# Layer 1 attention of a four-layer gated kernel: score products on two 64-row tiles, maxima turned by VectorE, and waits between layer 0's scatters

**Profiler page.** One profiled execution on the slowest core, in us unless ns is written; L12 is line 12 of the kernel. 1 busy time (PEld: TensorE's weight loads), 2 busy tenths in 40 slices (PEclk: granted clock), 3 DMA queues, 4 the chain that ended last, 5 costly groups with the idle time before them and its releaser, 6 DMA issues. The chain is left out here.

```text
span 1936.1 us, 35976 instructions
## 1 busy us (share of the span) xinstructions
PE 1708.7 (88%) x12221; PEld 1178.9 (61%) x12221; DVE 1329.8 (69%) x4195; ACT 942.6 (49%) x2227; POOL 789.5 (41%) x957
## 2 busy tenths in 40 slices
PE   6889988989988898899796777688999999988998
PEld 2444443647756777777684555455777777766445
DVE  8888873634466887878647888864567677666446
ACT  2666664213424777777544555334444444443352
POOL 3333321176746566664515554220143433333350
PEclk7999999999997999999897999799999999999998
DMA  4444420139853433342214533009000000030857
GB/s 111 100 126 97 104 56 29 67 124 357 306 139 79 87 92 86 83 88 63 85 36 112 161 100 78 17 32 329 1 33 22 33 10 2 13 98 20 261 193 307
DMA packets 180437, 200.41 MB, mean 104 GB/s; under 512 B 86500, under 2 KB 150129, under 8 KB 176928
## 3 DMA queue, kind: packets, MB, share of 16 engines
q1 hardware_dynamic: 161920, 155.92, 29.4%
q0 software_dynamic: 15168, 41.54, 6.0%
q10 hardware_dynamic: 3168, 0.66, 0.2%
HBM read 131.88 MB, written 75.44 MB: 107 GB/s over the span
## 5 line engine op out<-in xcount | busy, mean ns | idle before, releaser
L539 DVE TENSOR_REDUCE sbuf<-psum 128x2 f32<-128x512 f32 x256 | 164.9, 686 | 34.0 <-PE psum L352 33.0
L190 POOL TENSOR_TENSOR sbuf<-sbuf 128x1 f32<-128x1 f32 x128 | 73.3, 574 | 271.8 <-DVE sbuf L182 271.5
L2013 ACT ACTIVATE sbuf<-psum 128x512 f32<-128x512 f32 x256 | 138.1, 592 | 67.8 <-PE psum L1764 66.4
L3829 ACT ACTIVATE sbuf<-psum,sbuf 128x128 f32<-128x128 f32 x256 | 113.6, 455 | 88.9 <-DVE sbuf L3641 88.8
L681 ACT ACTIVATE sbuf<-psum 128x1024 f32<-128x1024 f32 x128 | 130.3, 1020 | 37.2 <-PE psum L374 29.7
L3921 POOL DMA_INDIRECT l_slot_inputs<-sbuf x96 | 97.1, 1011 | 100.0 <-DVE sbuf L3712 75.1
L3466 PE MATMUL psum<-sbuf 128*128 128x256 f32 x512 | 123.5, 384 | 4.9 <-DVE sbuf L3659 4.9
L3392 PE MATMUL psum<-sbuf 128*128 128x256 f32 x512 | 116.3, 380 | 0.8 <-ACT sbuf L3793 0.8
L352 PE MATMUL psum<-sbuf 112*128 112x256 bf16 x512 | 104.2, 288 | 12.6 <-DVE sbuf L539 7.7
L1889 DVE CUSTOM_DVE_ANT_0 sbuf<-psum,sbuf 128x128 f32<-128x128 f32 x512 | 112.6, 285 | 0.6 <-PE psum L1743 0.5
L3392 PEld LDWEIGHTS psum<-sbuf 128*128 128x128 f32 x512 | 96.7, 191 | 20.6 <-issue 9.0
(11 more groups left out here) (436 smaller groups left out, 4482.5 us busy)
## 6 DMA issues: line engine op xcount, KB each, us to landing
l_pair_outputs<-sbuf SPq DMA_DIRECT2D x24, 512.0 KB, 6.9
sbuf<-in_l_gu_pairs SPq DMA_DIRECT2D x32, 384.0 KB, 6.5
sbuf<-l_pair_outputs SPq DMA_DIRECT2D x16, 768.0 KB, 14.8
sbuf<-l_q_parts SPq DMA_DIRECT2D x16, 384.0 KB
l_q_parts<-sbuf SPq DMA_DIRECT2D x64, 96.0 KB, 2.2
sbuf<-l_q_parts SPq DMA_DIRECT2D x32, 192.0 KB
l_k_parts<-sbuf SPq DMA_DIRECT2D x64, 96.0 KB, 2.2
sbuf<-l_k_parts SPq DMA_DIRECT2D x32, 192.0 KB
```

The costliest lines, as they stand in the source:

```text
L539: dve.tensor_reduce(top3[:, 2 * hp:2 * hp + 2, c], score_bank[v % 2].rearrange("p (j t) -> p j t", j=2), AXX, ALU.max, negate=True).then_i ...
L2013: act.activation(e_t[i % 4][:, h * BANK:(h + 1) * BANK], turn_bank[:, h * BANK:(h + 1) * BANK], ACT.Exp).then_inc(*exped.up())
L3829: last = act.activation(e_t[u % 3][:, j * P:(j + 1) * P], score_bank[:, j * P:(j + 1) * P], ACT.Exp, bias=mt[:, j:j + 1], scale=rq[:, lo + ...
```

**Timings so far.**

- median of 3 executions: 1947.18 us (1935.4 to 1957.03)
- profiled execution, its own time: 1937.46 us
- profiled execution, span: 1936.1 us
- PE busy: 1708.7 us (88%)
- PE weight loads busy: 1178.9 us (61%)
- DVE busy: 1329.8 us (69%)
- ACT busy: 942.6 us (49%)
- POOL busy: 789.5 us (41%)
- mean granted TensorE clock: 0.952
- layer 1 score products: first at 595.2 us, last at 930.1 us
- layer 0 scatters: first at 387.4 us, last at 427.3 us

**Computes.**

```python
# layer 1 attention: hidden_states = layernorm(x), adapter = ctx_2048
q = split_heads(hidden_states @ Wq, q_len)
k = split_heads(hidden_states @ Wk, q_len)
v = split_heads(hidden_states @ Wv, q_len)
q = q * cos + _rotate_half(q) * sin
k = k * cos + _rotate_half(k) * sin
scores = jnp.einsum('bhqd,bhkd->bhqk', q, k) * inv_sqrt_d
scores = scores + attention_mask
scores = jnp.maximum(scores, jnp.finfo(scores.dtype).min)
w = jax.nn.softmax(scores.astype(jnp.float32), axis=-1)
attn_output = jnp.einsum('bhqk,bhkd->bhqd', w, v)
a_k = split_heads(adapter @ Wk, adapter_len)
a_v = split_heads(adapter @ Wv, adapter_len)
a_scores = jnp.einsum('bhqd,bhkd->bhqk', q, a_k) * inv_sqrt_d
a_scores = jnp.tanh(gate) * jax.nn.softmax(a_scores, axis=-1)
attn_output = attn_output + jnp.einsum('bhqk,bhkd->bhqd', a_scores, a_v)
return attn_output.transpose(0, 2, 1, 3).reshape(bsz, q_len, hid) @ Wo
```

**Change tried.** In layer 1, the columns of the query and key weights are ordered so that the heads fall into two sets of 16. Each stack holds the 48 rows of one set from partition 0 and those of the other from partition 64, with 16 heads in the free dimension where there were 32. Every score product takes 48 rows (51 where the maxima are subtracted) of one 64-row tile, and the two tiles alternate and write to different banks. `pe_adapter_turned` waits once for both halves of its bank where it waited for each. A stack is loaded by 6 DMAs of half the size where there were 3. The maxima are turned by VectorE, in blocks of 32 by 32, so that they lie on 128 partitions; ScalarE and GpSimd split them there, and SyncE sends them with 24 DMAs where there were 3. Some slots move, and TensorE's first slot comes behind the scores of the step. In layer 0, GpSimd waits ahead of each group of four scatters, but the first, for one more up-projection of the shared expert.

```diff
@@ -1274,6 +1274,8 @@
         for k in range(2):
             pool.wait_ge(*slots_ready.at(k + 1))
             for b in range(NB):
+                if b % 4 == 0 and (k or b):
+                    pool.wait_ge(*upped.at(LATE - 7 + 4 * k + b // 4))
                 pool_scatter(b, k)
 
...
-    N = N2
+    N, HT = N2, H1 // 2
     xn = mem.f32(PAIR * D)
     xt_t = [split_cols(mem.f32(KD * N), KD) for _ in range(2)]
     val, tmp = mem.f32(KD * N), mem.f32(KD * N)
     part_t = [mem.bf16(3 * KD * N) for _ in range(2)]
-    keys_raw = [mem.f32(H1 * S // 2) for _ in range(2)]
+    keys_raw = [mem.f32(HT * S // 2) for _ in range(2)]
     mask_t = [mem.f32(S) for _ in range(2)]
     max_t = [mem.f32(8) for _ in range(3)]
     top_t = [mem.f32(H1) for _ in range(2)]
-    top_full, top_rest = mem.f32(P, H1), mem.f32(P, H1)
-    top_row = [[mem.bf16(P, H1) for _ in range(3)] for _ in range(2)]
+    top_full, top_rest = mem.f32(32), mem.f32(32)
+    top_row = [mem.bf16(3 * 32) for _ in range(2)]
     y_t = mem.f32(D)
     d_t = [mem.f32(8 * P) for _ in range(3)]
     e_t = [mem.f32(8 * P) for _ in range(4)]
...
     wv_gated = split_cols(wide.f32(KD * D), KD)
-    last_raw = [low.f32(H1 * S // 2) for _ in range(2)]
+    last_raw = [low.f32(HT * S // 2) for _ in range(2)]
     low.at = max(low.at, m.l0f_weights.rows_at)
-    raw = [low.f32(H1 * S // 2) for _ in range(4)]
+    raw = [low.f32(HT * S // 2) for _ in range(4)]
     stack_raw = {"q": [raw[0], raw[2], last_raw[0]], "a": [raw[1], raw[3], last_raw[1]], "k": keys_raw}
-    stack = {n: [split_cols(a.bitcast(BF16), H1) for a in got] for n, got in stack_raw.items()}
+    stack = {n: [split_cols(a.bitcast(BF16), HT) for a in got] for n, got in stack_raw.items()}
     parts_dram = {n: m.dram(f"l1_{n}_parts", [NB, 3, D, S], BF16) for n in "aqk"}
 
     parts_out = [m.mark(f"tile_stored_{i}") for i in range(2)]
...
     KINDS = "aqk"
-    ONES_AT = 96
+    TILES, TOP_AT, TERM_ROWS = (0, 64), 48, 48
 
     def both(a, n):
         return a.unsqueeze(1).broadcast_to([P, n, S])
...
@@ -1726,33 +1728,32 @@
             last = pe.matmul(pro_bank[:, D:2 * D], m.ctxT[:, k, b * S:(b + 1) * S], wv_gated[:, k, :], start=(k == 0), stop=(k == KD - 1))
         last.then_inc(*v_made.up())
 
-    def pe_turn_top(b):
-        pe.wait_ge(*a_maxed.at(4 * b + 4))
-        pe_take_pro(top_kept, b + 1)
-        pe.transpose(pro_bank[0:H1, 0:P], top_t[b % 2], m.ident).then_inc(*top_turned.up())
-
     def pe_scores(n):
         b, s = divmod(n, 4)
         if s == 0:
-            pe.wait_ge(*stack_in["q"][b % 3].at(48 * (b // 3 + 1)))
-            pe.wait_ge(*stack_in["k"][b % 2].at(48 * (b // 2 + 1)))
+            pe.wait_ge(*stack_in["q"][b % 3].at(96 * (b // 3 + 1)))
+            pe.wait_ge(*stack_in["k"][b % 2].at(96 * (b // 2 + 1)))
         if n:
             pe.wait_ge(*mask_used.at(n))
         q3, k3 = stack["q"][b % 3], stack["k"][b % 2]
-        for j in range(8):
-            last = pe.matmul(self_bank[:, j * P:(j + 1) * P], q3[0:96, 8 * s + j, :], k3[0:96, 8 * s + j, :], start=True, stop=True)
+        for j in range(4):
+            for k, lo in enumerate(TILES):
+                at = (4 * k + j) * P
+                last = pe.matmul(self_bank[:, at:at + P], q3[lo:lo + TERM_ROWS, 4 * s + j, :], k3[lo:lo + TERM_ROWS, 4 * s + j, :], start=True, stop=True, tile_position=(lo, 0))
         last.then_inc(*scored.up())
 
     def pe_adapter_scores(n):
         b, s = divmod(n, 4)
         if s == 0:
-            pe.wait_ge(*stack_in["q"][b % 3].at(48 * (b // 3 + 1)))
-            pe.wait_ge(*stack_in["a"][b % 3].at(48 * (b // 3 + 1)))
+            pe.wait_ge(*stack_in["q"][b % 3].at(96 * (b // 3 + 1)))
+            pe.wait_ge(*stack_in["a"][b % 3].at(96 * (b // 3 + 1)))
         if n:
             pe.wait_ge(*a_maxed.at(n))
         q3, a3 = stack["q"][b % 3], stack["a"][b % 3]
-        for j in range(8):
-            last = pe.matmul(adapter_bank[:, j * P:(j + 1) * P], q3[0:96, 8 * s + j, :], a3[0:96, 8 * s + j, :], start=True, stop=True)
+        for j in range(4):
+            for k, lo in enumerate(TILES):
+                at = (4 * k + j) * P
+                last = pe.matmul(adapter_bank[:, at:at + P], q3[lo:lo + TERM_ROWS, 4 * s + j, :], a3[lo:lo + TERM_ROWS, 4 * s + j, :], start=True, stop=True, tile_position=(lo, 0))
         last.then_inc(*a_scored.up())
 
     def pe_turn(n):
@@ -1767,13 +1768,15 @@
     def pe_adapter_turned(n):
         b, s = divmod(n, 4)
         if s == 0:
-            pe.wait_ge(*top_in[b % 3].at(48 * (b // 3 + 1)))
+            pe.wait_ge(*top_in[b % 3].at(384 * (b // 3 + 1)))
         q3, a3 = stack["q"][b % 3], stack["a"][b % 3]
-        for h in range(2):
-            pe.wait_ge(*exped.at(4 * n + 1 + h))
-            for j in range(4 * h, 4 * h + 4):
-                last = pe.matmul(turn_bank[:, j * P:(j + 1) * P], a3[:, 8 * s + j, :], q3[:, 8 * s + j, :], start=True, stop=True)
-            last.then_inc(*turned.up())
+        pe.wait_ge(*exped.at(4 * n + 2))
+        for j in range(4):
+            for k, lo in enumerate(TILES):
+                at = (4 * k + j) * P
+                last = pe.matmul(turn_bank[:, at:at + P], a3[lo:lo + TOP_AT + 3, 4 * s + j, :], q3[lo:lo + TOP_AT + 3, 4 * s + j, :], start=True, stop=True, tile_position=(lo, 0))
+                if j == 3:
+                    last.then_inc(*turned.up())
 
     def pe_weigh(n):
...
 
     def pe_pro_slot(g):
-        for at, work in ((-26, pe_adapter_keys), (-24, pe_turn_x), (-22, pe_queries), (-16, pe_keys)):
+        for at, work in ((-28, pe_adapter_keys), (-24, pe_turn_x), (-22, pe_queries), (-16, pe_keys)):
             pair = in_pair(g, at)
             if pair:
                 work(pair)
-        for at, i, work in ((-4, 0, pe_turn_top), (-2, 0, pe_values), (4, 1, pe_turn_top), (7, 1, pe_values), (18, 0, pe_project_out), (29, 1, pe_project_out)):
+        for at, i, work in ((-2, 0, pe_values), (6, 1, pe_values), (18, 0, pe_project_out), (28, 1, pe_project_out)):
             pair = in_pair(g, at)
             if pair is not None:
                 work(2 * pair + i)
@@ -1817,11 +1820,11 @@
                 pe_weigh(u - 1)
             if 0 <= u < NS:
                 pe_adapter_turned(u)
-            pe_pro_slot(2 * u)
             if 0 <= u + AHEAD + 1 < NS:
                 pe_adapter_scores(u + AHEAD + 1)
             if 0 <= u + 3 < NS:
                 pe_scores(u + 3)
+            pe_pro_slot(2 * u)
             pe_pro_slot(2 * u + 1)
 
...
             dve.wait_ge(*top_turned.at(b - 1))
-        dve.tensor_reduce(top_t[b % 2][:, 8 * s:8 * s + 8], split_cols(adapter_bank, 8), AXX, ALU.max, negate=True).then_inc(*a_maxed.up())
+        top = top_t[b % 2].rearrange("p (k s j) -> p s k j", k=2, s=4)[:, s]
+        dve.tensor_reduce(top, adapter_bank.rearrange("p (k j t) -> p k j t", k=2, j=4), AXX, ALU.max, negate=True).then_inc(*a_maxed.up())
+
+    def dve_turn_top(b):
+        dve.wait_ge(*a_maxed.at(4 * b + 4))
+        if b:
+            dve.wait_ge(*top_left.at(b))
+        dve.transpose(top_full, top_t[b % 2]).then_inc(*top_turned.up())
 
     def dve_normalise(n):
         T3 = turn_t.rearrange("p (n r) -> p n r", r=32)
@@ -1939,6 +1949,8 @@
                 dve_adapter_max(u + AHEAD)
             if 0 <= u + 2 < NS:
                 dve_self_scores(u + 2)
+            if 0 <= u + AHEAD < NS and (u + AHEAD) % 4 == 3:
+                dve_turn_top((u + AHEAD) // 4)
             dve_pro_slot(2 * u)
             if u >= 3 and u % 2 and u <= NS + 1:
                 dve_turn_back((u - 3) // 2)
...
@@ -1979,18 +1991,15 @@
         act.wait_ge(*p_rest.at(n + 1))
         act.activation(split_cols(part_t[n % 2], 3)[:, 1], tmp, ACT.Copy).then_inc(*p_mid.up())
 
-    def act_keep_top(b):
+    def act_hi_top(b):
         act.wait_ge(*top_turned.at(b + 1))
         if b >= 2:
-            act.wait_ge(*top_in[(b - 2) % 3].at(48 * ((b - 2) // 3 + 1)))
-        if b:
-            act.wait_ge(*top_left.at(b))
-        act.activation(top_row[b % 2][0], pro_bank[0:H1, 0:P], ACT.Copy).then_inc(*top_hi.up())
-        act.activation(top_full, pro_bank[0:H1, 0:P], ACT.Copy).then_inc(*top_kept.up())
+            act.wait_ge(*top_in[(b - 2) % 3].at(384 * ((b - 2) // 3 + 1)))
+        act.activation(split_cols(top_row[b % 2], 3)[:, 0], top_full, ACT.Copy).then_inc(*top_hi.up())
 
     def act_mid_top(b):
         act.wait_ge(*top_left.at(b + 1))
-        act.activation(top_row[b % 2][1], top_rest, ACT.Copy).then_inc(*top_mid.up())
+        act.activation(split_cols(top_row[b % 2], 3)[:, 1], top_rest, ACT.Copy).then_inc(*top_mid.up())
 
     def act_projected(b):
         act.wait_ge(*projected.at(b + 1))
...
@@ -2013,19 +2022,19 @@
             act.activation(e_t[i % 4][:, h * BANK:(h + 1) * BANK], turn_bank[:, h * BANK:(h + 1) * BANK], ACT.Exp).then_inc(*exped.up())
 
     def act_pro_slot(g):
-        for at, work in ((-25, act_keep_adapter), (-23, act_keep_x)):
```

(40 more changed lines are left out.)

**Outcome.** Slower: a run takes 11.4% more time than it did.

The changed kernel takes 2165.92 us in the median of 10 executions (2161.37 to 2174.45), the kernel before 1945.42 us in 10. The ratio is 1.1137, with a 95% interval of 1.1109 to 1.1166: 11.4% slower, some 220 us. In the profiled executions the span went from 1936.1 to 2162.8 us, 226.7 us more.

What follows compares the result with a forecast made beforehand. The path of the negated maxima to the query stack was to bound each layer 1 batch: 3 x 4.8 + 23 x 0.43 + 2.0 = 26.3 us against 21.6, 75 us more in 16 batches; 2022 us, range 1925 to 2095.

Steps and rivals of the forecast that it cites:

- the sign: Whole kernel: slower, chance 0.73, against 0.19 for faster by over 1% and 0.08 for within 1%.
- The cost of one transfer: Sending of the maxima in layer 1: each new transfer of 16 pieces of 64 bytes issues in 0.43 us.
- The three steps between the product and the next send: Layer 1 attention, adapter product to next send of maxima: three steps of 4.8 us each, in place of 5.4 us.
- the whole 0.6 us of a step: Layer 1 attention: overlapping 64-row tiles take 0.6 us off a 5.4 us step; VectorE then limits at 4.8 us.
- The strongest way to be faster: Sending of the maxima: small transfers issue in 0.1 to 0.15 us, rows land before TensorE wants them; 1912 us.
- The gain of the tiles alone: Layer 1 score products on two tiles: 64 x 0.6 = 38 us saved, near 1910 us.
- The waits between the scatters: Layer 0: the waits follow the same pace as the scatters now; about 1 us expected.

**Why the prediction had the sign and not the size.**

The main cause of the measured slowdown is that the maxima of each batch go to the query stack in 24 DMAs in place of 3, on a path on which TensorE has to wait. Each issue holds SyncE's queue 0.63 us, so the 24 take 15.1 us, where the 3 took 2.0 us, and TensorE stands still 14.0 us in each of 16 batches. That is 224.8 us, where it was 5.1 us, and the span grew by 226.7 us. With only the first of the three parts of the maxima sent, so 8 transfers, the changed kernel took 1997.6 us, 168 us less, 0.66 us for each of the 256 transfers left out. With 6 larger transfers for the same data, and TensorE turning the maxima, it took 1987.2 us; with 3, 1960.4 us, 0.85% over the kernel before. The kernel before with VectorE turning the maxima and 12 transfers, and nothing of the tiles, took 2040.4 us, 99 us more.

The prediction said so: that this path bounds a batch, and that a batch is three steps, from TensorE's product on the maxima to the next send, plus the sending and 2.0 us of landing. It gave 26.3 us for a batch, 75 us more in all and 2022 us; measured were 35.8 us for a batch and 2166 us. The mechanism was right and two terms of the sum were too small. It also had TensorE stop for the maxima in every batch of the kernel before; the trace shows such a wait of the products in 7 of 16, 5.1 us in all, so the path had a microsecond or so of room in most of the others.

**The cost of one transfer**, the first term that failed, was put at 0.43 us, an estimate lower than the 0.503 (least) and the 0.586 us (median) of the kernel before, because the new pieces are smaller: 16 of 64 bytes, 1 KB in all, in place of 8 KB. It does not scale with them. The 1 KB transfers have the same least and median time, 0.503 and 0.589 us, and 24 in a row are 0.63 us apart. That is 23 x 0.2 = 4.6 us in a batch, some 74 us in all. The trace of before gave no ground for a discount by bytes: SyncE's loads of the adapter key stacks, 64 to 192 KB each, held the queue 0.34 us in the median and those of the query stacks 0.67 us, and the 8 KB transfers lay between. What makes one kind of issue longer than another was not tried. With the median of 0.586 us the prediction's own sum is 29.9 us and 132 us more, some 2079 us, which it named and did not choose. The Trainium skill ("DMA: Bandwidth & Descriptors", Anatomy of one DMA), in a section on transfers issued by GpSimd, puts sequencer dispatch at about 50 ns and most of a transfer's fixed cost at its completion. That does not carry over to this row of DMAs on SyncE's queue: they land 1.7 us behind their issue, but the landings overlap and are paid once, and 0.63 us is paid for each transfer.

**The three steps between the product and the next send**, the second term that failed, were put at 3 x 4.8 = 14.4 us and are 19.35 us. That is 4.95 us in a batch, 79 us in all, in three parts.

First, the 16.2 us from which it started was read from one batch, and batches take turns: in the kernel before, it is 16.6 us behind every second batch and 17.8 us behind the others on average (19.1 us there in most, with two projections of 1.95 us each in the three steps where the one that was read has one), and 17.2 us for all: 1.0 us.

Second, the tiles were expected to take 1.8 us off it and nothing of that is seen: with the clock kept up by extra matmuls the three steps are 17.3 us with the whole change, 17.2 us in the kernel before. What the moved slots took or gave in it was not tried apart. They do overlap: eight score products take 0.40 us in place of 0.61 to 0.65, as the prediction had it; the Trainium skill says that different tiles can load and multiply in parallel ("TensorEngine Tiling (Array Packing)"), and the trace agrees. But in these steps TensorE then waits for VectorE, 0.37 us and 1.37 us in one of them, and with the maxima in three transfers the self scores' waits for VectorE are 15.7 us in 300 us where they were 0.4 us. The prediction did say that VectorE would limit, but still counted the whole 0.6 us of a step.

Third, 2.1 us were not in the prediction at all. While TensorE waits 14 us its granted clock falls to 0.50 (1.2 GHz), and stays there for the first 4 us behind the wait: the query projection takes 3.25 us in place of 1.94. With extra matmuls that filled the wait altogether the clock was 0.97 between 606 and 920 us, where it was 0.76; product to the next turn of the scores was 2.62 us in place of 4.47 us, and the time to the next send 17.3 us in place of 19.35 us. That filler was itself too long, and the kernel took 2251.4 us. With half of it, which left a gap of 3.3 us, the clock fell all the same and the time was 2163.5 us, unchanged; so the 2 us are read from stretches of traces, and no total has given them back.

Together with what was forecast: 75 + 74 + 79 = 228 us, against 220 us measured.

**The strongest way to be faster**, small transfers that issue in 0.1 to 0.15 us, has no support: no transfer of the maxima took under 0.50 us.

**The gain of the tiles alone**, put at 38 us, is not there even without the added transfers. With three transfers all the rest of the change took 1960.4 us, a ratio of 1.0085 (1.0054 to 1.0115). The score products themselves gained what was expected, 53 ns each in place of 78, but TensorE then waited for VectorE, and the clock granted to it between 606 and 920 us was 0.90 in place of 0.99. An estimate from these two, 0.09 x 314 = 28 us of TensorE's time at the full clock, is more than the 16 us lost, so by its size the clock can account for all of them; what of them is the clock and what the moved slots or the merged wait on the exponentials is open; they were not tried apart. Nor was VectorE's turn of the maxima alone; it takes 0.2 us and nothing waits for it in the trace.

**The waits between the scatters** were put at 1 us. The last scatter starts 2.2 us later and the wait of the first expert products grows by 1.6 us, in traces in which the first scatter is already 0.8 us apart; they were not run alone. By the first send of the maxima the changed kernel is 1.7 us ahead (602.0 against 603.7 us), so they explain nothing of the 220 us.

**What to carry to other kernels.**

Count the issues on the path, not the bytes: before a layout is changed so that one row becomes many small transfers, multiply their number by the time that one issue holds its queue in the trace, undiscounted, and hold it against the slack of whoever waits. When a period has a pattern (here pairs of batches), read it over a whole pattern. And when the busiest engine gets faster, look for the engine that it will wait for before counting the saving; on TensorE long new waits also came with a lower clock (0.50 in the waits of 12 to 16 us), which took from the steps behind them.

**What the runs showed of the hardware.**

- The time of one issue on SyncE's queue did not fall with the size of these transfers: median 0.586 us for 8 KB (32 pieces), 0.589 us for 1 KB (16 pieces); the transfer with rows on two partitions, 64 apart, took 0.547 us.
- Where TensorE waited for the maxima, the product started 1.2 us after the end of the last issue in nearly all batches, with 3 transfers of the changed layout as with 24; in the kernel before it was mostly 1.3 to 1.4 us.
- The granted clock was 0.50 at the end of TensorE's wait of 13.2 us, and 0.52 over the next 4.2 us. A wait of 3.3 us came before 0.61 over the next 3.8 us. Short waits do not settle it: two of 0.38 and 1.37 us with 0.4 us of work between them came before 0.64 over 4.7 us with three transfers, and before 1.00 in the changed kernel. The kernel before, with few waits for VectorE in the self scores (0.4 us), was granted 0.99 between 606 and 920 us, the changed one with three transfers (15.7 us) 0.90. The Trainium skill ("TensorE: Matmul & The Clock Gate", HAM oscillation) warns of idle gaps as the cause. The long waits here agree; with three transfers the clock also fell with no wait over 2.9 us in the stage.
